# Gated attention and mixture of experts: which engine copies which piece of the turned exponentials

### What does this kernel compute?

```python
x = x + tanh(g_xattn) * attention(layernorm(x), ctx, ctx, mask, ...)   # change acts here
x = x + tanh(g_ffn) * moe(layernorm(x), ...)       # shared MLP + top 2 of 8 experts

# attention
scores = einsum('bhqd,bhkd->bhqk', qp, kp) / sqrt(256)
scores = where(mask, -inf, scores)
attn = softmax(scores)
out = einsum('bhqk,bhkd->bhqd', attn, vp)
```

### What does the change do?

The first piece (4 chunks, 128x512) is copied by DVE. The second (3 chunks, 128x384) and the third (3 chunks, in two instructions, since its last chunk has 80 rows) are copied by ACT. The wait for the earlier products that read `pt`, which each engine makes ahead of its first copy of a half, moves on ACT from the first piece to the second.

```diff
-DVE_BANK = 1
+DVE_BANK = 0
...
                 if i == DVE_BANK:
                     return
                 c0, m = CHUNKS[i]
-                if j == 0 and i == 0:
+                if j == 0 and i == 1:
 
                     act.wait_ge(pv_done, g * 2 + hf + 1)
                 act.wait_ge(t_full, g * TURNS + v + 1 + TURNS - NT + 1)
```

### What does the profiler show before the change?

The page is one execution under the profiler, slowest core; times in us unless marked ns, Lnnn a source line. Parts: engine busy times, 40 slices in busy tenths (PEclk is TensorE's granted clock), DMA queues, the critical chain, the costliest instruction groups (busy, mean ns, idle before and its releaser), DMA issues.

```text
span 554.1 us, 13284 instructions
## 1 busy us (share of the span) xinstructions
PE 514.1 (93%) x4255; PEld 467.8 (84%) x4255; DVE 455.7 (82%) x1084; ACT 394.9 (71%) x1194; POOL 147.9 (27%) x181
## 2 busy tenths in 40 slices
PE   5779899898888899999999999999999999999995
PEld 4566576676666679999999999999999999999994
DVE  3675787787887697987898998998999899998597
ACT  2488898898898864575586787787686677765382
POOL 3200100000100012003255355354465455432200
PEclk9989999999999999999999999999999999999998
DMA  7765724326211011072587677877876777661563
GB/s 223 213 149 131 227 72 123 97 76 229 59 49 51 18 59 38 22 248 85 176 287 239 229 236 250 247 247 207 254 261 203 247 220 240 227 200 39 169 212 105
DMA packets 71166, 92.32 MB, mean 167 GB/s; under 512 B 11605, under 2 KB 58069, under 8 KB 70997
## 3 DMA queue, kind: packets, MB, share of 16 engines
q1 hardware_dynamic: 66325, 79.08, 44.9%
q0 software_dynamic: 4512, 12.33, 7.5%
q10 hardware_dynamic: 288, 0.39, 0.2%
HBM read 72.27 MB, written 12.24 MB: 153 GB/s over the span
## 4 chain that ended last, share of the span: by engine, by line
PE 58%; issue 26%; DVE 10%; ACT 3%; DMA 2%; ACTq 1%; POOL 0%; SPq 0%; DVEq 0%; POOLq 0%
PE scores L990 22%; PE products_pv L1005 11%; PE turned L1005 11%; PE misc L990 7%; PE turned L976 1%; DVE pj_lo L1493 1%; PE misc L809 1%; ACT h_f L1190 1%; DVE X L1787 1%; PE turned L877 1%; DVE fc_lo L1368 1%; DMA w<-in_L_xattn_Wv_dram 1%; DVE ht_hi L1509 1%; DVE ht_lo L1515 1%; DMA q_rows<-q_lo 1%
## 5 line engine op out<-in xcount | busy, mean ns | idle before, releaser
L1106 ACT ACTIVATE prob<-scores,negmax 128x154 f32<-128x154 f32 x256 | 97.6, 401 | 23.8 <-DVE negmax L1320 23.7
L990 PE MATMUL scores<-rows_turned_hi,fc_hi 128*128 128x256 f32 (+1 forms) x372 | 104.2, 280 | 1.3 <-DVE fc_lo L1368 1.3
L990 PE MATMUL scores<-rows_turned_hi,fc_lo 128*128 128x256 f32 (+1 forms) x372 | 103.7, 279 | 0.0
L990 PE MATMUL scores<-rows_turned_lo,fc_hi 128*128 128x256 f32 (+1 forms) x372 | 103.7, 279 | 0.0
L1190 ACT ACTIVATE h_f<-scores,b_now 128x256 f32<-128x256 f32 (+1 forms) x186 | 73.5, 447 | 39.8 <-PE scores L990 27.1
L1136 ACT ACTIVATE pj_hi<-raw_pj 128x512 fp32r<-128x512 f32 x100 | 60.3, 628 | 48.7 <-PE turned L1005 48.0
L1320 DVE TENSOR_REDUCE negmax<-scores 128x2 f32<-128x308 f32 x128 | 59.3, 473 | 31.9 <-PE scores L863 30.4
L1005 PE MATMUL products_pv<-pj_hi,ht_hi 128*128 128x256 f32 x248 | 72.5, 292 | 1.2 <-DVE ht_lo L1521 0.4
L990 PEld LDWEIGHTS scores<-rows_turned_hi,fc_hi 128*128 128x128 f32 x372 | 70.4, 189 | 2.7 <-issue 2.7
L1515 DVE TENSOR_TENSOR ht_lo<-h_f,ht_hi 128x512 fp32r<-128x512 f32 (+1 forms) x112 | 69.7, 623 | 3.0
L990 PEld LDWEIGHTS scores<-rows_turned_hi,fc_lo 128*128 128x128 f32 x372 | 70.6, 190 | 0.0
(11 more groups left out here) (223 smaller groups left out, 1401.4 us busy)
## 6 DMA issues: line engine op xcount, KB each, us to landing
raw_pj<-in_L_ffn_Wproj_dram SPq DMA_DIRECT2D x46, 512.0 KB, 5.1
raw_fc<-in_L_ffn_Wfc_dram SPq DMA_DIRECT2D x23, 1024.0 KB, 5.0
q_rows<-q_hi SPq DMA_DIRECT2D x56, 64.0 KB, 2.0
v_blocks<-fc_lo POOLq DMA_DIRECT2D x4, 640.0 KB, 5.9
vs<-v_blocks SPq DMA_DIRECT2D x4, 640.0 KB, 4.8
X<-in_x_dram SPq DMA_DIRECT2D x8, 256.0 KB, 4.4
x_rows<-y SPq DMA_DIRECT2D x8, 256.0 KB, 2.1
raw_fc<-in_L_ffn_Wfc_s_dram SPq DMA_DIRECT2D x2, 1024.0 KB, 6.0
```

The source lines that it names most:

```text
L990: last = mm(h_bank[p][:, c * BN:c * BN + tiles * P], w[:, k, hid], xx[:, k, 0:tiles * P], start=k == 0 and i == 0, stop=k == KC - 1 and i ...
L1106: last = A(prob[:, n, h * KV:(h + 1) * KV], s_bank[(g * UNITS + u) % S_BANKS][:, (h - h0) * KV:(h - h0 + 1) * KV], ACT.Exp, bias=negmax[:, ...
```

### What were the times without the change?

| What | Before |
|---|---|
| median of 3 runs | 556.19 us (554.3 to 556.66) |
| profiled execution, its own time | 555.9 us |
| its span in the trace | 554.1 us |
| busy over the span: PE, DVE, ACT | 93%, 82%, 71% |
| busy of 20 us in attention (120 to 140 us): PE, DVE, ACT | 17.79, 15.73, 17.08 us |
| granted TensorE clock, mean | 0.988 |

### What was predicted before the run?

The prediction took ScalarE (ACT) in attention as close to the bound, busy 17.08 of 20 us. Copy time saved 3.1 us, plus 1 from order, minus 1 to ACT's waits for maxima: about 3 us, so 553.0 us, range 548.0 to 558.5.

### What happened to the run time?

Slower: a run takes 1.3% more time than it did.

| What | Before | After |
|---|---|---|
| median | 555.84 us (4 runs, 554.3 to 556.66) | 562.91 us (4 runs, 561.08 to 565.45) |
| ratio after/before | | 1.0128 (95%: 1.0099 to 1.0157) |
| profiled execution, its span | 555.9 us, 554.1 us | 565.45 us, 563.7 us |
| mean granted TensorE clock | 0.988 | 0.969 |

The account below looks back on a forecast made before the run.

Parts of the forecast that it names:

- The copies' sizes: Attention, each step: ACT copies 384 columns in an estimated 0.51 us, DVE 512 in about 0.68 us.
- saving of 3.1 us: Attention: ACT copies 384 columns in place of 512, giving back 0.10 us a step over 32 steps.
- Should come earlier in most steps: Attention, TensorE's third transposes: DVE's first-piece copy comes earlier than ACT's; of 11.0 us waited, 1 us counted as gain.
- The gain forecast: Whole kernel, from attention alone: 3.1 + 1 - 1, about 3 us faster.
- The rival named: Attention: longer DVE copy ahead of unit 4n+2's maxima; ACT's waits grow 0.13 us every step, near 560 us; slower 0.18.

### Why was the prediction wrong?

**Forecast: about 3 us faster, 553.0 us, in 548.0 to 558.5. Measured: 562.91 us, 7.1 us slower (1.0128, 1.0099 to 1.0157).** The main cause is TensorE's clock. In unit 9 VectorE (DVE) does the layer-norm statistics, 1.15 us, and only then its copy of the first piece; TensorE, which needs that bank for the third piece, stands 1.8 us in unit 10, and behind such stands its granted clock fell from 2.4 to 1.2 GHz for some microseconds. The same instructions from unit 9 to 15 take 8.53 us at full clock and 11.2 us at a mean of 0.70; three groups of the profile lose 6.4 us so. When TensorE instead repeated score matmuls in that gap, with DVE's order and copies untouched, the clock stayed at 1.00 between 60 and 190 us and the kernel took 556.55 us, 6.4 us under the change.

**The copies' sizes: right.** ScalarE (ACT), whose saving of 3.1 us was the largest term of the forecast, was to take 0.51 us for 384 columns and took 0.50; DVE was to take 0.68 us for 512 and took 0.68.

**"Should come earlier in most steps", the step that failed.** The forecast held that DVE's copy of the first piece, queued behind the next unit's maxima, would come earlier than ACT's, and counted 1 us of gain for it. It listed what DVE's copy leaves behind (the subtraction, denominators and output of units 2, 6 and 14) and not what it meets in units 1, 5, 9 and 13: the statistics in unit 9. It also missed the place behind the last unit, where the copy now stands behind a norm that waits for GpSimd; the end of attention went from 11.60 to 13.60 us. In a group at full clock TensorE waited 0.30, 0.76 and 0.37 us for the first piece in units 10, 14 and 2 before, and 1.80, 0.30 and 0.65 us after: earlier in one, later in two. Instead of freeing 1 us, the order raised these waits between 60 and 190 us from 11.0 to 15.8 us and the longest from 1.1 to 1.8 us.

**The clock was not in the sum.** The profile of before showed it at 1.00 through all of attention behind 40 us, so it looked like a constant. In these runs it fell mostly behind long waits. With one wait of TensorE added, which made it stand 1.6 to 1.7 us in unit 10 of six groups, the kernel before went from 555.88 to 563.84 us and had a lower clock behind three of the six stands. Such a stand costs an estimated 0.36 us by itself (8.31 for 7.95 us), so about 2 of these 8 us. The Trainium skill says in "TensorE: Matmul & The Clock Gate", Part 1, that a monitor of how busy TensorE has been gates its clock between 1.2 and 2.4 GHz; the traces agree, with 0.50 granted in a 5-us window soon after a stand.

**The gain forecast: not there at full clock either.** Full-clock groups take 21.14 us before and 21.19 with the change: what is won in one stretch (0.53 us) is given back in the one with unit 10 (0.58). With DVE's copy ahead of the statistics a group takes 20.34 us and the kernel 553.69 us; with the copy also ahead of the norm at the end 551.94 us, 3.3 us under the kernel before. That it is the size forecast is a coincidence as far as is shown: it is another kernel, whose order differs too, and no run separates what ScalarE's shorter copy gave from what the order gave.

**The rival named had the right direction for a wrong reason.** It held that DVE's copy, longer by 0.13 us in every step, would delay the maxima that ACT waits for and end near 560 us. These waits of ACT did grow, from 15.3 to 21.2 us, but with the same pieces and DVE's copy ahead of the statistics and of the last norm they are 13.5 us. With the pieces as in the change and the copy only moved ahead of the statistics, the time fell by 9 us, so the size of the piece is not the main cost.

What stays open: why the clock fell behind some of these stands and not behind others of the same length (one group of the change kept 1.00 behind its 1.8 us), and how the 7 us between the medians divide, since the profiled run of the change is its slowest. The copy moved ahead of the norm at the end, alone, gave 2.0 us in its trace and none in its median (565.38 us beside 562.91 and 566.33 of the change); on top of the copy moved ahead of the statistics it went with 1.75 us (553.69 to 551.94).

### What carries over to other kernels?

When work is handed from one engine to another, list what the new engine does directly ahead of it in program order, unit by unit, and look for the longest item, not the average load. Ask of every new wait of TensorE how long it stands there in one piece: a stand that the surrounding slack would absorb can still cost microseconds through the clock. Two tests tell this apart cheaply: keep TensorE busy in the gap with repeated matmuls, or compare the same instructions at full and at low granted clock within one trace.

### What was not expected of the hardware?

Stands of TensorE of 1.6 to 1.8 us, amid work that kept it busy for most of the time, were followed by falls of its clock to 1.2 GHz: five of the six in unit 10 of the change, and three of the six added to the kernel before. Between 60 and 190 us, stands of up to 1.1 us in the kernel before were not, nor those of up to 1.3 us with DVE's copy moved ahead of the statistics and of the last norm. But a long stand is not needed everywhere: in that same kernel the clock fell in the first group, where no stand between 36 and 46 us is over 0.7 us. So the fall behind the first stand of the others may not be due to it. The window of that fall, at a granted clock of 0.50:

```profile
44.00:46.00 2.00, 2.00 (x18) 0.85 (x10) 0.00 (x0) 0.76 (x4) 0.00 (x0) 0.50 0.52 90
```

The fall comes late: in the trace of the change, a score matmul 0.3 us behind the stand still takes 0.39 us and one 2.2 us behind it 0.61. It also varies from run to run: the unaltered change gave 561.53 us at a mean clock of 0.980 and 566.86 us at 0.965. The same page of the Trainium skill says of the slow matmuls at a kernel's start that their number varies from run to run, with 6, 11 or 14 of them in one kernel. Here it is falls in the middle of the kernel that vary.
